# A six-layer transformer stack on eight cores: another order of the second tile's steps in the last three layers, and the down products taken in parts

## The chip, the cores and the metric

The program runs on one Trainium2 chip, the same code on 8 cores, each with an eighth of the batch. The metric is device time in microseconds (us) of the slowest core. TensorE is called PE in the rows (its weight loads PEld), VectorE DVE, ScalarE ACT, GpSimd POOL, and SyncE, which issues the DMAs, SP.

## The reference, cut to what matters

Six layers are added to a running `x` one after another; the change touches the last two of them, written as three steps in the kernel (block attention, its gated feed-forward, and the look-up-table feed-forward).

```python
x = x + _L1_attn_ref(_layernorm(x), ...)   # block attention and its gated FFN
x = x + _L1_ffn_ref(_layernorm(x), ...)    # FFN whose weights come from a table of 16 values
...
# inside _L1_attn_ref, blocks of 4 tokens, 16 heads of 16:
h = rmsnorm(x, attn_norm_w); qkv = bitlinear(h, qkv_w)   # activations rounded to 8 bits per row
q, k = apply_rope(q), apply_rope(k)
attn = softmax(causal(q @ k.T * HD**-0.5)); ctx = attn @ v
x1 = x + bitlinear(ctx, o_w)
hn = rmsnorm(x1, ffn_norm_w); gate, val = split(hn @ ffn_up_w.T)
return x1 + bitlinear(silu(gate) * val, ffn_down_w)
# inside _L1_ffn_ref, 688 inner columns:
h = silu(x @ gate.T) * (x @ up.T); return h @ down.T
```

## The kernel before

Each core has 256 tokens (8 sequences of 32) of width 256, held as two tiles of 128 tokens, tile 0 and tile 1. Weights are loaded and prepared long before the end; in the last 70 us there is no transfer but the store of the result. The class `Tail` writes these last three layers as one program per engine: for each engine a list of steps such as `att["scores"](0, 0)`, `ffn["gated"](1, 1)` or `last["down"](0, 0)`. The first number is the tile; `att` is `block_attention`, `ffn` is `block_ffn`, `last` is `lut_ffn`. Nothing reorders the steps: each engine takes its list from top to bottom, and between engines there are only semaphores. So a step that waits holds up everything that is written below it on its engine, whichever tile that belongs to. The two tiles use different buffers and different banks of PSUM, and the lists interleave them so that one tile can work while the other waits.

The path of one tile through the steps:

- Attention. VectorE `norm` (L2223 to L2227) gives the mean square and the normalised tile; GpSimd `square_root` (L2205) takes the power -1/2 of it; VectorE `rms_quantise` (L2233, then the helper `quantise`, L1989 to L1995) rounds to integers `bl_hr`; TensorE `turn_h` transposes them (L2345); ScalarE `take_hq` (L2001) copies them out of PSUM; TensorE `project` (L2352); ScalarE `take_qkv` (L2316, L2318) makes `bl_R`; VectorE `rotate` (L2243 to L2248); TensorE `shift` (L2360) moves keys and values to the neighbouring tokens; GpSimd `own_score` (L2210) and VectorE `scores` (product L2256, sum L2260, mask L2262, maximum L2264, subtraction L2266); ScalarE `exponential` (L2322); VectorE `weights` (L2272 to L2276); GpSimd `own_value` (L2214) and VectorE `weigh` (L2285 to L2291); VectorE `context_quantise` makes `bl_cr`; TensorE `turn_c` and `output` (L2366, L2372) with ScalarE `take_cq` between them; VectorE `residual` (L2301).
- Gated feed-forward. ScalarE `square`, VectorE `mean_square` (L2411), GpSimd `root` (L2403), VectorE `norm` (L2415), TensorE `turn_h` (L2461), ScalarE `take_h`, VectorE `hT_rest`; TensorE `ups`, 12 products of 512 columns, 6 for the gate and 6 for the value; ScalarE `silu`; VectorE `gated` (product L2425, then `quantise` to `bf_gr`, then L2428); TensorE `turn_g` (L2475), ScalarE `take_g` (L2001), TensorE `down` (L2481); VectorE `residual` (L2433, L2436 and the statistics L204 to L208).
- Last feed-forward. GpSimd `root` (L214), VectorE `norm` (L225), TensorE `turn_x` (L2575), ScalarE `take_x`, VectorE `xT_rest`; TensorE `gates` and `ups`, 12 products of 344 columns each; ScalarE `silu`; VectorE `gated` (L2545, `lf_h`); TensorE `turn_h` (L2596, 6 transposes); ScalarE `take_h` in three parts (4 chunks, 1, 1; L2567); VectorE `hT_rest` in the same three parts; TensorE `down`, 18 products of 256 columns over 6 chunks (3 for each, since every fp32 product is split in a head and a rest: L196, L197, L198 of `split_product`); VectorE `add` (L2550), and the store.

## Time and profile before

| what | us |
|---|---|
| median of the three runs shown (486.70, 499.05, 509.14) | 499.05 |
| profiled execution, its own time | 489.05 |
| its span, slowest core (core 2) | 486.9 |
| spans of the eight cores | 481.2 to 486.9 |
| TensorE busy in the span | 393.7 (81%) |
| VectorE busy | 329.1 (68%) |
| ScalarE busy | 241.6 (50%) |
| GpSimd busy | 162.3 (33%) |

The busy shares are of the whole span. The part that the change touches begins at about 419 us of it and lasts to the end; there the trace is read stretch by stretch. All starts are counted from the first instruction of the core.

### The profile page before, as it was taken

Reading aid. Unit: us, or ns where it says so; the run is one execution under the profiler, and the core shown is the slowest. Engines: PE = TensorE matmul, PEld = TensorE weight load, DVE = VectorE, ACT = ScalarE, POOL = GpSimd, SP = SyncE. Lnnn points to the kernel's source line nnn. Section 1 sums busy time; section 2 is a strip of 40 time slices with the busy share of each in tenths; the row PEclk is TensorE's granted clock in tenths of the full one; section 3 lists DMA queues with packets and bytes.
Section 4 is the critical chain, followed back from the end, with each engine's and each line's share of the span. In section 5 each row is a group of like instructions: output and inputs, shape, how many; then the busy total and the mean of one; then the engine's idle time right before and its main releaser. Section 6 shows DMA issues by size and latency. Waiting matters only on the chain.

```text
span 486.9 us, 6951 instructions; the slowest of 8 cores (481.2 to 486.9 us)
## 1 busy us (share of the span) xinstructions
PE 393.7 (81%) x2425; PEld 296.8 (61%) x2425; DVE 329.1 (68%) x746; ACT 241.6 (50%) x489; POOL 162.3 (33%) x219
## 2 busy tenths in 40 slices
PE   0599876887899799969887898998877998565686
PEld 0598543454766676656666797986644675434475
DVE  0899999798866689749626556446769843676432
ACT  0687475777756456614545454444347854023120
POOL 0353538545923067910001131115534531110000
PEclk9999899799999999989897999999999999966688
DMA  8993320000040024120049743539513400000000
GB/s 225 343 341 123 129 87 1 1 1 1 8 166 0 2 77 120 15 78 0 1 128 281 214 134 99 172 120 214 140 43 90 87 0 1 0 1 0 1 0 22
DMA packets 8642, 42.20 MB, mean 87 GB/s; under 512 B 2592, under 2 KB 3360, under 8 KB 5664
## 3 DMA queue, kind: packets, MB, share of 16 engines
q1 hardware_dynamic: 8176, 41.37, 28.7%
q10 hardware_dynamic: 432, 0.40, 0.3%
q8 instruction: 19, 0.31, 0.3%
q14 instruction: 15, 0.12, 0.1%
HBM read 40.32 MB, written 1.44 MB: 86 GB/s over the span
## 4 chain that ended last, share of the span: by engine, by line
PE 43%; DVE 31%; ACT 10%; issue 8%; DMA 5%; POOL 1%; ACTq 1%; DVEq 0%; SPq 0%; POOLq 0%
PE ps L196 8%; PE ps L198 6%; PE ps L197 6%; PE ps L809 5%; DVE lu_pair L361 4%; DMA ex_loaded<-L_experts 3%; PE ps L1948 3%; DVE kn_sums L1019 2%; DVE lut_weights L361 2%; DMA lu_index<-L_idx 2%; PE ps L1345 2%; ACT l1x_prob L728 2%; DVE l0x_prob L654 2%; DVE lu_bit L325 2%; DVE ex_h L1651 2%
## 5 line engine op out<-in xcount | busy, mean ns | idle before, releaser
L1011 ACT ACTIVATE kn_squares<-ps 128x512 f32<-128x512 f32 (+1 forms) x68 | 40.5, 598 | 21.0 <-PE ps L198 16.1
L1019 DVE TENSOR_REDUCE kn_sums<-kn_squares 128x4 f32<-128x512 f32 (+1 forms) x68 | 42.0, 675 | 8.1 <-ACT kn_squares L1011 8.1
L172 POOL TENSOR_TENSOR ex_rest<-ex_loaded,ex_head 128x256 fp32r<-128x256 f32 x36 | 28.0, 806 | 48.4 <-ACT ex_head L1507 47.9
L789 PE MATMUL ps<-ctxT,QO 128*128 128x257 f32 x128 | 36.4, 419 | 1.2 <-ACT QO L1920 0.6
L214 POOL TENSOR_TENSOR rstd_all<-veps_all,minus_half 128x1 f32<-128x1 f32 x12 | 7.1, 591 | 85.9 <-DVE veps_all L208 85.8
L344 POOL TENSOR_SCALAR lu_pair<-lu_low_bit,lu_difference,lu_table 128x536 f32<-128x536 int32 x18 | 21.2, 1183 | 30.8 <-DVE lu_pair L361 30.8
L196 PE MATMUL ps<-kn_wk_head,kn_ctx_head 128*128 128x512 f32 (+1 forms) x68 | 29.8, 439 | 2.0 <-ACT kn_squares L1011 1.0
L789 PEld LDWEIGHTS ps<-ctxT,QO 128*128 128x128 f32 x128 | 23.4, 200 | 8.4 <-issue 3.8
L197 PE MATMUL ps<-kn_wk_rest,kn_ctx_head 128*128 128x512 f32 (+1 forms) x68 | 26.8, 394 | 0.0
L198 PE MATMUL ps<-kn_wk_head,kn_ctx_rest 128*128 128x512 f32 (+1 forms) x68 | 26.8, 394 | 0.0
L1117 POOL TENSOR_TENSOR sa_rsin<-sa_qk,sin 128x256 f32<-128x256 f32 (+1 forms) x20 | 14.3, 758 | 33.6 <-ACT sa_qk L1245 33.6
L728 ACT ACTIVATE l0x_prob<-ps,l0x_nb 128x257 f32<-128x257 f32 x32 | 14.9, 474 | 21.2 <-DVE l0x_nb L647 21.2
L728 ACT ACTIVATE l1x_prob<-l1x_prob,l1x_nb,rq 128x257 f32<-128x257 f32 x32 | 18.9, 592 | 10.4 <-DVE l1x_nb L637 10.4
L196 PE MATMUL ps<-ex_head,ex_xT_head 128*128 128x384 f32 x64 | 23.8, 372 | 0.2 <-DVE ex_xT_rest L172 0.2
L172 POOL TENSOR_TENSOR sa_wqkv_rest<-sa_wqkv_loaded,sa_wqkv_head 128x256 fp32r<-128x256 f32 x20 | 17.7, 914 | 17.5 <-ACT sa_wqkv_head L890 17.5
L196 PEld LDWEIGHTS ps<-kn_wk_head,kn_ctx_head 128*128 128x128 f32 (+1 forms) x68 | 12.3, 181 | 17.6 <-issue 9.8
L361 DVE COPY_PREDICATED lu_pair<-lu_bit,lu_pair 128x536 f32<-128x536 int32 x24 | 20.0, 835 | 4.4 <-ACT lu_pair L337 2.6
L172 DVE TENSOR_TENSOR ex_hT_rest<-ps,ex_hT_head 128x384 fp32r<-128x384 f32 x16 | 8.9, 558 | 20.6 <-ACT ex_hT_head L1675 20.6
L198 PE MATMUL ps<-ex_head,ex_xT_rest 128*128 128x384 f32 x64 | 22.1, 346 | 0.0
L197 PE MATMUL ps<-ex_rest,ex_xT_head 128*128 128x384 f32 x64 | 22.1, 345 | 0.0
L337 ACT ACTIVATE lu_pair<-lu_low_bit,lu_table,lu_difference 128x536 f32<-128x536 int32 x24 | 19.5, 828 | 2.6 <-DVE lut_weights L361 2.6
L1641 ACT ACTIVATE ex_sg<-ps 128x384 f32<-128x384 f32 x16 | 7.7, 490 | 21.5 <-PE ps L198 21.5
(333 smaller groups left out, 1137.0 us busy)
## 6 DMA issues: line engine op xcount, KB each, us to landing
ex_loaded<-L_experts SPq DMA_DIRECT2D x8, 1152.0 KB, 6.6
l1x_rkr<-key_norm_scratch SPq DMA_DIRECT2D x32, 128.5 KB, 3.2
sa_wqkv_loaded<-L_wqkvT SPq DMA_DIRECT2D x1, 2560.0 KB, 26.3
s_wo<-L_Wo SPq DMA_DIRECT2D x1, 2048.0 KB, 20.3
sa_wo<-L_woT SPq DMA_DIRECT2D x1, 2048.0 KB, 9.8
lw_wo<-L_Wo SPq DMA_DIRECT2D x1, 2048.0 KB, 20.4
l1q_wq<-L_WqT SPq DMA_DIRECT2D x1, 2048.0 KB, 9.8
s_wqT<-L_WqT SPq DMA_DIRECT2D x1, 1536.0 KB, 13.6
```

Of the source, the lines that this page charges most:

```text
L172: return eng.tensor_tensor(rest.bitcast(F32R), src, head, ALU.subtract)
L196: eng.matmul(out, r[0][0], r[1][0], start=start, stop=False)
L197: eng.matmul(out, r[0][0], r[1][1], start=False, stop=False)
L198: return eng.matmul(out, r[0][1], r[1][0], start=False, stop=stop)
L337: eng.activation(self.value(c, v), self.low_of(c), ACT.Identity, bias=self.table[:, 2 * v:2 * v + 1], scale=self.diff[:, v:v + 1]).then_in ...
L344: eng.tensor_scalar(self.value(c, v), self.low_of(c), self.diff[:, v:v + 1], self.table[:, 2 * v:2 * v + 1], ALU.mult, ALU.add).then_inc(s ...
L361: eng.copy_predicated(self.value(c, to), self.bit_of(c, bit), self.value(c, other)).then_inc(self.chosen, 1)
L728: eng.activation(prob[p][:, g, :], src, ACT.Exp, bias=nb[p][:, g:g + 1], scale=scale, accum_out=sums[p][:, g:g + 1]).then_inc(sm["exp"], 1)
L789: eng.matmul(ps[:, g, 0:CS], q, ctxT, start=not masked, stop=True).then_inc(sm["scored"], 1)
L809: mm = eng.matmul(ps[:, TL, D:2 * D], Y[t][:, h, :], Bw[:, h, :], start=(h == lo), stop=(h == hi - 1))
L1011: eng.activation(self.squares[n % self.RING][0:m, :], self.pl.ps[0:m, self.BANKS[n % 2], :], ACT.Square).then_inc(s["squared"], 1)
L1019: eng.tensor_reduce(self.sums[0:m, c, a * GQ:(a + 1) * GQ], self.squares[n % self.RING][0:m, :].rearrange("p (h d) -> p h d", h=GQ), AX.X, ...
```

## The change

Nothing is computed otherwise; every instruction of before is there once. What changes is the order on three engines, and two steps are cut so that their halves can stand apart.

- `scores` is cut in three: `scores` keeps the product, `score_sums` has the sum over the head, `maxima` the mask, maximum and subtraction. For tile 0 VectorE now has `scores`(0), `norm`(1), `score_sums`(0), `rms_quantise`(1), `maxima`(0), `weights`(0).
- On GpSimd `square_root`(1) stands ahead of `own_value`(0).
- `gated` of `ffn` is cut in `gated` (the product) and `gated_quantise`. Between the two of tile 0 VectorE now has the attention's `residual`(1).
- `last["xT_rest"](0)` stands ahead of `ffn["gated"](1)`.
- TensorE's `ups` of `ffn` is cut in `gates` and `ups`; for tile 1 the transposes `last["turn_x"](0)` stand between them. `last["gates"](0)` stands ahead of `ffn["turn_g"](1)`, and `last["ups"](0)` is cut in its two halves with `ffn["down"](1)` between them.
- `last["down"]` takes a range of chunks and waits for each of the three parts of `hT_rest` only where it first needs it. `down`(0) is cut after three chunks, with `turn_h`(1) between.

```diff
@@ block_attention, vector
+        def score_sums(t, p):
+            a = s["att"]
+            n = t * ATT
             eng.wait_ge(a, n + 1)
             eng.wait_ge(s["own_score"], t + 1)
             eng.tensor_reduce(sc[p][:, :, :], prod[p][:, :, :, :], AX.X, ALU.add).then_inc(a, 1)
+
+        def maxima(t, p):
...
@@ block_ffn, vector
             eng.tensor_tensor(g[p][:, :], bank(t, 1), sg[p][:, :], ALU.mult).then_inc(s["g"], 1)
+
+        def gated_quantise(t, p):
             eng.wait_ge(s["g"], t + 1)
...
@@ lut_ffn, tensor
-        def down(t, p):
-            eng.wait_ge(s["hT_rest"], 3 * t + 3)
-            for c in range(NC):
+        def down(t, p, lo=0, hi=NC):
+
+            for c in range(lo, hi):
+                for n, part in enumerate(parts):
+                    if c == part[0].start:
+                        eng.wait_ge(s["hT_rest"], 3 * t + n + 1)
...
@@ Tail, gpsimd
         att["root"](1)
+        att["square_root"](1)
         att["own_value"](0, 0)
-        att["square_root"](1)
@@ Tail, tensor
         last["ups"](1, 1)
-        last["down"](0, 0)
+        last["down"](0, 0, 0, 3)
         last["turn_h"](1, 1)
+        last["down"](0, 0, 3)
         last["down"](1, 1)
```

The lists are read most easily in the order of the instructions. First VectorE at the start of the attention layer; the digit behind `bl_sc`, `bl_sx` or `bl_h` is the tile, and `bl_rs` and `x` here are tile 1's.

```order
-L2260 TENSOR_REDUCE bl_sc0_288<-bl_prod0_276 128x64
-L2262 TENSOR_TENSOR bl_sc0_288<-bl_sc0_288,bl_bmask_242 128x64
-L2264 TENSOR_REDUCE bl_mx0_292<-bl_sc0_288 128x16
-L2266 TENSOR_TENSOR bl_sx0_290<-bl_sc0_288,bl_mx0_292 128x64
 L2223 SCALAR_TENSOR_TENSOR bl_rs2_267<-rstd_all_53,mv_all_52 128x1
 L2226 TENSOR_SCALAR bl_rs2_267<-bl_rs2_267 128x1
 L2227 TENSOR_SCALAR x1_265<-x_sb_49,mv_all_52,rstd_all_53 128x256
-L2272 TENSOR_REDUCE bl_sum0_294<-bl_sx0_290 128x16
-L2274 RECIPROCAL bl_inv0_296<-bl_sum0_294 128x16
-L2276 TENSOR_TENSOR bl_sx0_290<-bl_sx0_290,bl_inv0_296 128x64
+L2264 TENSOR_REDUCE bl_sc0_288<-bl_prod0_276 128x64
 L2233 SCALAR_TENSOR_TENSOR bl_h1_279<-x1_265,bl_rs2_267,bl_norm_240 128x256
```

Between tile 1's `norm` and its rounding (which begins with L2233) there now stands only the sum of tile 0's scores; mask, maximum, subtraction and weights of tile 0 come behind the rounding.

Next TensorE in the last layer, in the change, from the end of `ups`(1) on; `lf_hT0` is tile 0's input of the down products, `lf_h1` what `turn_h`(1) transposes. Before, rows 875 and 876 stood behind row 885.

```order
872 L196 MATMUL ps<-lf_head_238,lf_hT0_head_334 128x256
873 L197 MATMUL ps<-lf_rest_239,lf_hT0_head_334 128x256
874 L198 MATMUL ps<-lf_head_238,lf_hT0_rest_335 128x256
875 L2612 MATMUL ps<-ident_50,lf_h1_341 128x128 x5
876 L2612 MATMUL ps<-ident_50,lf_h1_341 48x128
877 L196 MATMUL ps<-lf_head_238,lf_hT0_head_334 128x256
878 L197 MATMUL ps<-lf_rest_239,lf_hT0_head_334 128x256
```

The transposes of tile 1 moved ahead of nine of the 18 down products of tile 0.

Last TensorE around `ffn["turn_g"](1)`, as pieces of the difference; `bf_gr1` is what it transposes, `bf_gT1` the input of `ffn["down"](1)`, `lf_xT0` that of the last layer's gate and up products of tile 0.

```order
-L2575 MATMUL ps<-ident_50,lf_xn0_328 128x128 x2
-L2475 MATMUL ps<-ident_50,bf_gr1_321 128x128 x4
 L196 MATMUL ps<-lf_head_238,lf_xT0_head_330 128x344
 L197 MATMUL ps<-lf_rest_239,lf_xT0_head_330 128x344
...
-L2481 MATMUL ps<-bl_wd_225,bf_gT1_323 128x256 x4
+L2490 MATMUL ps<-ident_50,bf_gr1_321 128x128 x4
 L196 MATMUL ps<-lf_head_238,lf_xT0_head_330 128x344
 L197 MATMUL ps<-lf_rest_239,lf_xT0_head_330 128x344
...
+L2496 MATMUL ps<-bl_wd_225,bf_gT1_323 128x256 x4
```

The 12 gate products stood between `turn_g`(1) and `down`(1); now they stand ahead of `turn_g`(1), and 6 of the 12 up products stand between the two.

## Rows read from the trace of the kernel before

**Rows 1.** Timeline of all engines, 419 to 426 us: start, duration, engine, line, [idle before <-releaser]
```profile
419.50 0.96 DVE L2256 TENSOR_TENSOR bl_prod<-ps,bl_R 128x768 f32<-128x768 f32 x1
...
422.56 0.26 ACT L2322 ACTIVATE bl_sx<-bl_sx 128x64 f32<-128x64 f32 x1 [8.71 <-DVE bl_sx L2266]
...
423.96 0.62 POOL L2214 TENSOR_TENSOR bl_prod<-bl_R,bl_sx 128x256 f32<-128x256 f32 x1 [3.90 <-DVE bl_sx L2276]
424.54 0.55 POOL L2205 TENSOR_TENSOR bl_rs<-bl_rs,minus_half 128x1 f32<-128x1 f32 x1
425.19 0.48 DVE L2233 SCALAR_TENSOR_TENSOR bl_h<-x,bl_rs,bl_norm 128x256 f32<-128x256 f32 x1 [1.31 <-POOL bl_rs L2205]
```
**Rows 2.** Timeline, 429 to 431 us, where `rotate`(1) begins
```profile
429.93 0.47 ACT L2318 ACTIVATE bl_R<-ps,bl_fac 128x256 f32<-128x256 f32 x1
430.43 0.69 DVE L2243 TENSOR_TENSOR bl_rc<-bl_R,bl_cos 128x512 f32<-128x512 f32 x1
```
**Rows 3.** Timeline, 446 to 450 us, around `gated`(0) of the gated feed-forward
```profile
446.41 0.69 DVE L2425 TENSOR_TENSOR bf_g<-ps,bf_sg 128x512 f32<-128x512 f32 x1 [1.99 <-PE ps L198]
...
447.09 0.39 PE L2372 MATMUL ps<-bl_wo,bl_cqT 128*128 128x256 bf16 x2 [0.57 <-ACT bl_cqT L2001]
...
448.71 0.47 DVE L2301 SCALAR_TENSOR_TENSOR x<-ps,bl_fac,x 128x256 f32<-128x256 f32 x1
...
448.78 0.73 PE L2475 MATMUL ps<-ident,bf_gr 128*128 128x128 f32 x4 [1.30 <-DVE bf_gr L1995]
...
449.93 0.67 ACT L2001 ACTIVATE bf_gT<-ps,minus_magic 128x512 bf16<-128x512 f32 x1
```
**Rows 4.** Timeline, 461 to 471 us, from `turn_g`(1) to the last layer's `gates`(1)
```profile
461.89 0.66 PE L2475 MATMUL ps<-ident,bf_gr 128*128 128x128 f32 x4 [2.17 <-DVE bf_gr L1995]
...
465.43 1.04 PE L2481 MATMUL ps<-bl_wd,bf_gT 128*128 128x256 bf16 x4
...
468.46 0.88 DVE L2545 TENSOR_TENSOR lf_h<-ps,lf_sg 128x688 f32<-128x688 f32 x1
...
469.71 0.44 PE L2575 MATMUL ps<-ident,lf_xn 128*128 128x128 f32 x2 [1.36 <-DVE lf_xn L225]
...
471.08 0.43 PE L196 MATMUL ps<-lf_head,lf_xT_head 128*128 128x344 f32 x1 [0.28 <-DVE lf_xT_rest L172]
```
**Rows 5.** Chain that ended last: start, time on the chain, one product of 344 columns each
```profile
465.05 0.29 PE ps L197
...
472.29 0.16 PE ps L196
```
**Rows 6.** Windows of TensorE: stretch, length, busy (count), granted clock, DMA share, GB/s
```profile
449.30:452.60 3.30, 1.67 (x8) 0.50 0.00 0
...
463.00:466.20 3.20, 3.20 (x15) 0.50 0.00 0
466.40:478.20 11.80, 10.17 (x69) 1.00 0.00 0
...
480.00:483.30 3.30, 2.94 (x14) 0.50 0.00 0
```
**Rows 7.** Timeline, 474 to 485 us, from `down`(0) and `gated`(1) of the last layer to the last addition
```profile
474.97 0.28 PE L196 MATMUL ps<-lf_head,lf_hT_head 128*128 128x256 f32 x1
...
475.24 0.87 DVE L2545 TENSOR_TENSOR lf_h<-ps,lf_sg 128x688 f32<-128x688 f32 x1 [2.37 <-PE ps L198]
...
476.02 0.28 PE L196 MATMUL ps<-lf_head,lf_hT_head 128*128 128x256 f32 x1
...
477.37 0.88 PE L2596 MATMUL ps<-ident,lf_h 128*128 128x128 f32 x6
...
478.28 0.91 ACT L2567 ACTIVATE lf_hT_head<-ps 128x512 fp32r<-128x512 f32 x3 [4.25 <-PE ps L2596]
...
480.36 0.58 PE L196 MATMUL ps<-lf_head,lf_hT_head 128*128 128x256 f32 x1 [2.11 <-DVE lf_hT_rest L172]
...
484.32 0.42 DVE L2550 TENSOR_TENSOR x_sb<-ps,x_sb 128x256 f32<-128x256 f32 x1 [4.02 <-PE ps L198]
```
**Rows 8.** Groups of VectorE by form, 478 to 484 us: busy, mean ns | idle before
```profile
L172 DVE TENSOR_TENSOR lf_hT_rest<-ps,lf_hT_head 128x512 fp32r<-128x512 f32 x1 | 0.7, 692 | 1.3 <-ACT lf_hT_head L2567 1.3
```

More of the change, by code:

```diff
@@ L2260, in scores @@
             eng.tensor_reduce(sc[p][:, :, :], prod[p][:, :, :, :], AX.X, ALU.add).then_inc(a, 1)
+        def maxima(t, p):
+            a = s["att"]
+            n = t * ATT
             eng.wait_ge(a, n + 2)
@@ L2302, in residual @@
                                      op0=ALU.mult, op1=ALU.add).then_inc(s["x1"], 1)
-        return dict(norm=norm, rms_quantise=rms_quantise, rotate=rotate, scores=scores, weights=weights, weigh=weigh,
+        return dict(norm=norm, rms_quantise=rms_quantise, rotate=rotate, scores=scores, score_sums=score_sums, maxima=maxima, weights=weights, weigh=weigh,
                     context_quantise=context_quantise, residual=residual)
@@ L2438, in residual @@
             tile_stats(pl, eng, t)
-        return dict(mean_square=mean_square, norm=norm, hT_rest=hT_rest, gated=gated, residual=residual)
+        return dict(mean_square=mean_square, norm=norm, hT_rest=hT_rest, gated=gated, gated_quantise=gated_quantise, residual=residual)
     def scalar(eng):
@@ L2462, in turn_h, with half, gates @@
             mm.then_inc(s["hturned"], 1)
-        def ups(t, p):
-            eng.wait_ge(s["hT_rest"], t + 1)
-            for n, sem in enumerate((s["gate"], s["val"])):
-                for k in range(KC):
-                    mm = split_product(eng, bank(t, n), [x[:, k, :] for x in hT[p]], [x[:, k, n * I:(n + 1) * I] for x in up],
-                                       k == 0, k == KC - 1)
-                mm.then_inc(sem, 1)
+        def half(t, p, n, sem):
+            for k in range(KC):
+                mm = split_product(eng, bank(t, n), [x[:, k, :] for x in hT[p]], [x[:, k, n * I:(n + 1) * I] for x in up],
+                                   k == 0, k == KC - 1)
+            mm.then_inc(sem, 1)
+        def gates(t, p):
+            eng.wait_ge(s["hT_rest"], t + 1)
+            half(t, p, 0, s["gate"])
+        def ups(t, p):
+            half(t, p, 1, s["val"])
         def turn_g(t, p):
@@ L2482, in down @@
             mm.then_inc(s["down"], 1)
-        return dict(turn_h=turn_h, ups=ups, turn_g=turn_g, down=down)
+        return dict(turn_h=turn_h, gates=gates, ups=ups, turn_g=turn_g, down=down)
     return Stage(gpsimd=gpsimd, vector=vector, scalar=scalar, tensor=tensor)
@@ L2576, in turn_x, with half_products @@
             mm.then_inc(s["xturned"], 1)
-        def half_products(t, p, a, sem):
-            for m in range(2):
+        def half_products(t, p, a, sem, halves=(0, 1)):
+            for m in halves:
                 for k in range(KC):
@@ L2655, in vector @@
         att["norm"](1, 1)
+        att["score_sums"](0, 0)
+        att["rms_quantise"](1, 1)
+        att["maxima"](0, 0)
         att["weights"](0, 0)
-        att["rms_quantise"](1, 1)
         att["weigh"](0, 0)
@@ L2663, in vector @@
         att["scores"](1, 1)
+        att["score_sums"](1, 1)
+        att["maxima"](1, 1)
         ffn["norm"](0, 0)
@@ L2670, in vector @@
         att["residual"](1, 1)
+        ffn["gated_quantise"](0, 0)
         ffn["mean_square"](1, 1)
@@ L2675, in vector @@
         last["norm"](0, 0)
+        last["xT_rest"](0, 0)
         ffn["gated"](1, 1)
-        last["xT_rest"](0, 0)
+        ffn["gated_quantise"](1, 1)
         ffn["residual"](1, 1)
@@ L2733, in tensor @@
         ffn["turn_h"](0, 0)
+        ffn["gates"](0, 0)
         ffn["ups"](0, 0)
@@ L2739, in tensor @@
         ffn["turn_h"](1, 1)
+        ffn["gates"](1, 1)
+        last["turn_x"](0, 0)
         ffn["ups"](1, 1)
-        last["turn_x"](0, 0)
+        last["gates"](0, 0)
         ffn["turn_g"](1, 1)
-        last["gates"](0, 0)
+        last["ups"](0, 0, (0,))
         ffn["down"](1, 1)
-        last["ups"](0, 0)
+        last["ups"](0, 0, (1,))
         last["turn_x"](1, 1)
```

10 lines of the change are left out of this document (6 added, 4 removed).

## Prediction

> **What bounds the kernel now.** The change begins at 419 us, so I read only what follows, and first the timeline of all engines. In this part no engine is full. The two tiles hand work from TensorE to ScalarE to VectorE and back, and the end is set by one chain through both tiles. What matters is each idle time that stands on that chain, and the speed of TensorE in the long runs of products.
>
> Idle times first. VectorE waits 1.31 us for GpSimd's inverse root before tile 1's rounding [rows 1]. TensorE waits 2.17 us for tile 1's rounded gate [rows 4]. It waits 2.11 us for the last tile's `hT_rest`, and the end follows behind 18 products [rows 7].
>
> Then the clock. The granted clock is not constant here: 0.50 in 463.0 to 466.2 and in 480.0 to 483.3, which is 1.2 GHz, and 1.00 (2.4 GHz) in 466.4 to 478.2 [rows 6]. One product of 344 columns takes 0.29 us of the chain at the lower level and 0.16 at the upper [rows 5]. Both low stretches follow a pause of TensorE: 2.17 us ahead of 461.89 and 2.11 us ahead of 480.36 [rows 4, 7]. The pause of 1.36 us before 469.71 was followed by no fall [rows 4, 6], but the one of 1.30 us before 448.78, in a thin stretch, was: 0.50 from 449.3 on [rows 3, 6]. So a pause over 2 us has cost the clock, and one of 1.3 us may or may not.
>
> **The change part by part.** I move along the chain and count each term as a shift of everything behind it; minus is earlier.
>
> A. *Attention, VectorE and GpSimd.* GpSimd's power for tile 1 (0.55) stands behind `own_value`(0) (423.96, 0.62), and that waits for tile 0's weights [rows 1]. In the new order `norm`(1) follows the product that begins at 419.50, so its input for GpSimd is there at about 420.9, `own_value`(0) is no longer ahead of it, and the power is done at about 421.4. VectorE gets to tile 1's rounding only after product, `norm`(1) and the sum of scores. Product, sum, mask, maximum and subtraction together filled 419.50 to 422.5, where the exponential begins [rows 1]; with `norm`(1) (0.7) in and the three small ones (0.7) out, the rounding comes at about 422.3 and waits for nothing. The 1.31 us go. What is late next: `norm`(1) stood between tile 0's subtraction and its weights and hid the exponential. Now VectorE waits there for 0.26 us of ScalarE [rows 1] plus two handoffs of some 0.04: +0.33. GpSimd's `own_value`(0) now runs beside `weigh`(0), which needs it only at its second instruction. The rounding is 425.19 - 422.3 = 2.9 us earlier, of which `take_hq`(1) loses some 0.4 because it stands behind the exponential on ScalarE. `rotate`(1) began at 430.43, when both `bl_R` was ready (429.93 + 0.47 = 430.40) and VectorE free [rows 2]. In the new order `bl_R` is ready near 427.9, and VectorE, which comes 1.0 earlier, is the one that decides. So A = -1.31 + 0.33 = -1.0. Bounds: -1.31, if the exponential is hidden after all, and -0.4, if `own_value`(0) (0.62) and VectorE's product beside it held each other up for its whole length.
>
> On that last point the rows of before are silent: `own_value`(0) ran 423.96 to 424.58 while VectorE was idle [rows 1]. The Trainium skill (SBUF — State Buffer, "Who interferes with whom", and the reading of its diagram) says that VectorE and GpSimd share one pair of ports, held by whoever starts first for a whole instruction, and that a VectorE instruction takes part only in a fast mode or with two inputs in SBUF; `weigh`'s first product has one input in PSUM. By that rule the hold-up would be nothing at this product and A stays at -1.0; by a lock that takes every instruction A would be -0.4.
>
> B. *Gated product of tile 0.* VectorE's product ends at 447.10, and tile 1's `residual` now comes before the rounding. It waits for the output product, which runs 447.09 to 447.48 [rows 3]: 0.40 idle, then 0.47 less the usual overlap. Rounding and `turn_g`(0) are 0.85 later. Part of it was slack: `turn_g` ended at 449.51, but ScalarE was in tile 1's `square` and took the result only at 449.93 [rows 3], 0.42 late. Now `square`(1) is done before. If the longer pause makes the four transposes run at the lower level, they take some 0.35 more. B = +0.85 - 0.42 = +0.4 to +0.75; I take +0.5. The gain for tile 1's norm buys nothing, since its transposes stand behind `down`(0) on TensorE in both orders.
>
> C. *Tile 1's gate, TensorE.* Two transposes now stand between the gate and value products of tile 1. Two cost 0.44 at the upper level [rows 4]: +0.45. In exchange tile 0's 12 gate products of the last layer can start right behind the value products, in a time in which TensorE waited 2.17 us for `bf_gr` [rows 4]. Before, `down`(1) came 465.4 - 461.9 = 3.5 us behind `turn_g`(1), because 12 products stood between, nine of them at 0.29 [rows 4 to 6]. Now 6 stand between: 6 x 0.16 = 1.0, and ScalarE's `take_g` decides, 0.7 (transposes) + 0.7 (copy, as in [rows 3]) = 1.4. That is -2.1. The four products of `down`(1) took 1.04 at the lower level and should take 0.6 at the upper one, since the pause that preceded the fall is now filled: -0.4. C = +0.45 - 2.1 - 0.4 = -2.1 (rounded). If the clock is low here nevertheless, the 12 gate products take 3.4 us and delay `turn_g`(1) by what they exceed the 2.2: C is then about 0.
>
> D. *The wide products of tile 1.* From `down`(1) the chain is residual, statistics, root, `gated`(0) at 468.46, norm, `turn_x`(1) at 469.71, and `gates`(1) at 471.08 [rows 4]; its order is unchanged. But TensorE has less to do meanwhile: only 6 up products (1.0 us) are left behind `down`(1), so its pause before `turn_x`(1) grows from 1.36 to 2.5 us: `down`(1) now begins at 461.9 + 0.45 + 1.4 = 463.7, its four products (0.4 of issue) and the six (1.0) end at 465.1, and `turn_x`(1) comes at 469.7 - 2.1 = 467.6. Both pauses over 2 us were followed by a stretch of some 3.2 us at the lower level [rows 6]. Three us of dense products at half speed hold 10 products in place of 19: 3.0 x (1 - 0.16/0.29) = +1.35. I take D = +1.4; the bounds are 0 and 24 x 0.13 = +3.1.
>
> E. *The last transposes.* `lf_h` of tile 1 is ready at 475.24 + 0.87 = 476.1, but `turn_h`(1) began at 477.4 behind `down`(0) [rows 7]: -1.3. What is late next: VectorE's list still has tile 0's `add` ahead of `hT_rest`(1), and `add` now waits for the nine products that moved behind the transposes. They took 476.02 to 477.44, 1.4 us [rows 7]. ScalarE's first copy and the other two need 0.91 + 0.04, after which `hT_rest` began; now VectorE is held for 1.4 + 0.4 (the addition), 0.9 later. The down products now need only the first of the three parts, which takes 0.69 [rows 8]: it was done at 478.28 + 0.91 + 0.04 + 0.69 = 479.9, and the products began at 480.36: -0.4. E = -1.3 + 0.9 - 0.4 = -0.8.
>
> F. *The last 18 products.* They took 480.36 to 484.3 = 3.95 us, 3.3 of them at 0.50 [rows 6, 7]. The same 18 of tile 0 took 474.97 to 477.4, 2.4 us, at 1.00 [rows 6, 7]. The pause before them shrinks from 2.11 to about 0.4 + 0.7 + 0.1 = 1.2 us, under the 1.36 that was followed by no fall. F = -1.5; if the clock falls all the same, 0.
>
> Sum: -1.0 + 0.5 - 2.1 + 1.4 - 0.8 - 1.5 = -3.5 us. The profiled execution took 489.05, so 485.5. The median of the runs shown is 499.05, 2.0% above the profiled execution, and I carry the same difference over: 499.05 - 3.5 = 495.5. This is 0.7%, inside the 2% that a measurement of this kernel tells about from no change.
>
> **The rivals.**
>
> 1. *The clock holds in D too.* For it: the pause of 1.36 us. Against it: both pauses over 2 us. Then D is 0: -4.9, and with every bound on the good side -5.4: 493.9.
>
> 2. *The clock takes back what the order gains.* It falls in D and also before the last 18 products (F = 0). For it: the fall behind the pause of 1.30 us. The sum is -2.0: 497.1.
>
> 3. *Slower.* One mechanism, TensorE's clock in the last layer: with its work packed earlier and longer pauses between, the lower level lies over C, D and F at once. Then C is 0, D +3.1, F 0, and the nine down products ahead of `turn_h`(1) take 1.9 us in place of 1.05 (474.97 to 476.02 [rows 7]) and make E -0.1: -1.0 + 0.5 + 0 + 3.1 - 0.1 + 0 = +2.5: 501.6. It decides once C and F are both lost: the other terms then sum to -1.0 + 0.5 - 0.1 = -0.6, and five wide products at 0.29 (5 x 0.13) make up for it. Against it: the pause of 2.17 us that preceded the fall at 463 is filled with products in the new order, so the level should be high through C.
>
> 4. *The change does nothing at the end.* The gains in A and C lie ahead of a chain through the other tile that I have not seen, and only E counts: -0.8: 498.3. Against it: at each point of the chain I looked at what else its step waits for.
>
> **How the numbers follow.** Forecast (-2.6 to -4.4) 0.5; rival 1 (to -5.4) 0.15; rival 2 with rival 4 (-2.6 to 0) 0.27; rival 3 0.05; beyond -5.4 0.03. The forecast's own range is 494.6 to 496.5 on the scale of the median. The three runs themselves lie from 486.70 to 509.14, so a median of a few runs may fall at the scale of the profiled execution, 485.5, as well as at 495.5. The low end is the lowest run less the better bound, 486.7 - 4.7 = 482; the high end is the median with rival 3's loss, less what 2 in 10 leave out: 501. Faster by over 2% would need 10 us, twice the sum of all good bounds: 0.05. Slower by over 2% is four times rival 3: 0.02. Within 2%: 0.93.
>
> **What would show it.** In the profile of the changed kernel VectorE's wait of 1.31 for GpSimd is gone and one of 0.3 for ScalarE's exponential is there (A). VectorE waits 0.4 for the output product between gated product and residual (B). `down`(1) begins 1.4 us behind `turn_g`(1) and not 3.5 (C). The granted clock in the gate and up products of tile 1 is 0.50 for some 3 us (D). `hT_rest`(1) waits for `add`(0), 0.9 us behind ScalarE's copies (E). The last 18 products take 2.4 us at 1.00 (F). A wide-product run wholly at 1.00 would prove D wrong; last products at 0.50 would prove F wrong; a `rotate`(1) that waits for `bl_R` would prove A wrong.

## The result, and the profile after

| what | before | changed |
|---|---|---|
| median of six runs each, us | 499.46 | 494.61 |
| lowest and highest of them | 486.25 to 509.14 | 491.48 to 505.53 |
| ratio changed to before, of the runs that count as undisturbed | | 1.0136, 95% interval 1.0069 to 1.0204 |
| profiled execution, its own time | 489.05 | 494.00 |
| its span, slowest core | 486.9 (core 2) | 491.9 (core 0) |

By its ratio the change costs 1.4%, where the forecast was a gain of 0.7% (495.5 us). By the medians it gains 4.9 us. Both cannot be the work of the change, and this section and the experiments are mostly about which is. The ratio counts a run as undisturbed when neither die of the chip (cores 0 to 3, cores 4 to 7) lags the other and its time is near the lowest, and that does not notice when both dies, or a pair of cores in each, run at a lower clock.

The view of all cores of the changed kernel shows it at once. Each row is a core, its span and its mean granted TensorE clock.

```profile
core 0: 491.9 us, clock 0.878
core 1: 488.9 us, clock 0.873
core 2: 482.0 us, clock 0.928
core 3: 477.1 us, clock 0.943
core 4: 480.0 us, clock 0.940
core 5: 477.4 us, clock 0.943
core 6: 476.5 us, clock 0.939
core 7: 480.8 us, clock 0.936
```

Cores 0 and 1 have a clock near 0.88 and end 6.9 us or more behind all others. The other six end at 476.5 to 482.0, where the eight cores of before ended at 481.2 to 486.9 with clocks of 0.92 to 0.94. In the windows of TensorE (stretch, length, busy, granted clock, DMA share, GB/s) of core 0, and under it of core 4, the loss stands far ahead of the last layers:

```profile
0.00:200.00 200.00, 163.48 (x977) 0.95 0.29 99
200.00:400.00 200.00, 181.58 (x1151) 0.82 0.36 111
...
270.00:380.00 110.00, 103.49 (x533) 0.81 0.44 135
```

```profile
0.00:200.00 200.00, 162.41 (x977) 0.97 0.30 99
200.00:400.00 200.00, 176.26 (x1205) 0.96 0.36 111
```

Between 200 and 400 us core 0 is granted 0.82, core 4 0.96, and the changed order begins behind that, at 429.58 us of core 0. I call a core held when its mean clock over the whole kernel is under 0.91, and free otherwise. To read the change I use the stretch from the first score product of tile 0 to the last addition, which every core has: 419.50 to 484.32 = 64.8 us before [rows 1, 7], 429.58 to 489.31 = 59.7 us now. The rows of the changed kernel below are of core 0, its slowest, and answer to those of before in their order.

Attention, timeline of all engines, against [rows 1] and [rows 2]:

```profile
429.58 0.96 DVE L2256 TENSOR_TENSOR bl_prod<-ps,bl_R 128x768 f32<-128x768 f32 x1
...
430.94 0.65 POOL L2205 TENSOR_TENSOR bl_rs<-bl_rs,minus_half 128x1 f32<-128x1 f32 x1 [0.80 <-DVE bl_rs L2226]
...
432.22 0.48 DVE L2233 SCALAR_TENSOR_TENSOR bl_h<-x,bl_rs,bl_norm 128x256 f32<-128x256 f32 x1
...
434.72 0.26 ACT L2330 ACTIVATE bl_sx<-bl_sx 128x64 f32<-128x64 f32 x1 [10.79 <-DVE bl_sx L2274]
...
435.01 0.26 DVE L2280 TENSOR_REDUCE bl_sum<-bl_sx 128x16 f32<-128x64 f32 x1 [0.32 <-ACT bl_sx L2330]
...
435.85 0.96 DVE L2293 TENSOR_TENSOR bl_prod<-ps,bl_sx 128x768 f32<-128x768 f32 x1
435.89 0.62 POOL L2214 TENSOR_TENSOR bl_prod<-bl_R,bl_sx 128x256 f32<-128x256 f32 x1 [4.31 <-DVE bl_sx L2284]
...
437.12 0.47 ACT L2326 ACTIVATE bl_R<-ps,bl_fac 128x256 f32<-128x256 f32 x1
...
439.20 0.68 DVE L2243 TENSOR_TENSOR bl_rc<-bl_R,bl_cos 128x512 f32<-128x512 f32 x1
```

The wait of 1.31 us at L2233 is gone and one of 0.32 for the exponential has come. `rotate`(1) begins 9.62 us behind the first product in place of 10.93. `bl_R` had been ready for 1.6 us by then, so `rotate`(1) does not wait for it.

Gated product of tile 0, against [rows 3]:

```profile
455.48 0.69 DVE L2433 TENSOR_TENSOR bf_g<-ps,bf_sg 128x512 f32<-128x512 f32 x1 [2.30 <-PE ps L198]
...
456.60 0.48 DVE L2309 SCALAR_TENSOR_TENSOR x<-ps,bl_fac,x 128x256 f32<-128x256 f32 x1 [0.43 <-PE ps L2380]
...
458.64 1.11 PE L2490 MATMUL ps<-ident,bf_gr 128*128 128x128 f32 x4 [2.08 <-DVE bf_gr L1995]
...
459.79 0.69 ACT L2001 ACTIVATE bf_gT<-ps,minus_magic 128x512 bf16<-128x512 f32 x1 [1.86 <-PE ps L2490]
```

VectorE waits 0.43 ahead of the residual. ScalarE takes the transposes 0.04 after their end, no longer 0.4, but the four transposes take 1.11 in place of 0.73.

From tile 1's rounded gate to the last layer's wide products, against [rows 4]:

```profile
471.89 0.66 PE L2490 MATMUL ps<-ident,bf_gr 128*128 128x128 f32 x4 [0.59 <-DVE bf_gr L1995]
...
473.35 0.61 PE L2496 MATMUL ps<-bl_wd,bf_gT 128*128 128x256 bf16 x4
...
475.73 0.87 DVE L2560 TENSOR_TENSOR lf_h<-ps,lf_sg 128x688 f32<-128x688 f32 x1
...
476.98 0.44 PE L2590 MATMUL ps<-ident,lf_xn 128*128 128x128 f32 x2 [2.08 <-DVE lf_xn L225]
...
478.35 0.43 PE L196 MATMUL ps<-lf_head,lf_xT_head 128*128 128x344 f32 x1 [0.28 <-DVE lf_xT_rest L172]
```

`down`(1) begins 1.46 us behind `turn_g`(1) in place of 3.54. TensorE's pause before `turn_x`(1) is 2.08, longer than the 1.36 of before.

The windows of TensorE in the last layer, against [rows 6]:

```profile
463.00:468.80 5.80, 5.00 (x13) 0.50 0.01 3
469.50:489.20 19.70, 15.64 (x106) 1.00 0.02 7
...
486.80:489.30 2.50, 2.48 (x18) 1.00 0.16 52
```

The first row is the gate and value products of tile 1 in the gated feed-forward, which run at the lower level on this core. From 469.5 to the end the clock is at the upper of its two levels without a break, over the pause of 2.08 too. Before it fell twice in that part.

The end, against [rows 7]:

```profile
482.51 0.88 DVE L2560 TENSOR_TENSOR lf_h<-ps,lf_sg 128x688 f32<-128x688 f32 x1 [2.38 <-PE ps L198]
...
483.44 0.88 PE L2612 MATMUL ps<-ident,lf_h 128*128 128x128 f32 x6
...
484.35 0.91 ACT L2582 ACTIVATE lf_hT_head<-ps 128x512 fp32r<-128x512 f32 x3 [3.05 <-PE ps L2612]
...
485.61 0.42 DVE L2565 TENSOR_TENSOR x_sb<-ps,x_sb 128x256 f32<-128x256 f32 x1 [2.23 <-PE ps L198]
485.95 1.07 DVE L172 TENSOR_TENSOR lf_hT_rest<-ps,lf_hT_head 128x512 fp32r<-128x512 f32 x3
...
486.69 0.38 PE L196 MATMUL ps<-lf_head,lf_hT_head 128*128 128x256 f32 x1 [1.12 <-DVE lf_hT_rest L172]
...
489.31 0.42 DVE L2565 TENSOR_TENSOR x_sb<-ps,x_sb 128x256 f32<-128x256 f32 x1 [2.29 <-PE ps L198]
```

The transposes begin as soon as `lf_h` is there. ScalarE has copied by 485.26, VectorE is then held by the addition and turns to `hT_rest` at 485.95. The last 18 products take 2.6 us in place of 3.95.

### The profile page after: what moved, and what is told of

Same layout as the page of the kernel before. It is cut to its first block, busy times and chain, and to the rows that moved or that the text cites. A ratio compares the mean times of both kernels' runs of the same rounds, so it can differ in the third digit from the quotient of the medians.

```text
span 491.9 us, 6950 instructions; the slowest of 8 cores (476.5 to 491.9 us)
## 1 busy us (share of the span) xinstructions
PE 412.0 (84%) x2424; PEld 313.6 (64%) x2425; DVE 327.2 (67%) x746; ACT 240.5 (49%) x489; POOL 160.0 (33%) x219
## 3 DMA queue, kind: packets, MB, share of 16 engines
HBM read 40.32 MB, written 1.44 MB: 85 GB/s over the span
## 4 chain that ended last, share of the span: by engine, by line
PE 52%; DVE 27%; ACT 9%; issue 7%; DMA 2%; ACTq 1%; POOL 1%; DVEq 0%; SPq 0%; POOLq 0%
PE ps L196 9%; PE ps L197 8%; PE ps L198 8%; PE ps L809 5%; DVE lu_pair L361 4%; PE ps L1948 4%; DVE kn_sums L1019 2%; DVE lut_weights L361 2%; PE ps L1345 2%; DMA lu_index<-L_idx 2%; DVE lu_bit L325 2%; PE ps L789 2%; PE ps L1804 2%; ACT l1x_prob L728 2%; PE ps L1662 2%
## 5 line engine op out<-in xcount | busy, mean ns | idle before, releaser
L789 PE MATMUL ps<-ctxT,QO 128*128 128x257 f32 x128 | 39.0, 443 | 0.6 <-ACT QO L1920 0.6
L789 PEld LDWEIGHTS ps<-ctxT,QO 128*128 128x128 f32 x128 | 25.1, 214 | 8.4 <-issue 4.2
L196 PE MATMUL ps<-ex_head,ex_xT_head 128*128 128x384 f32 x64 | 26.5, 414 | 0.2 <-DVE ex_xT_rest L172 0.2
L197 PE MATMUL ps<-ex_rest,ex_xT_head 128*128 128x384 f32 x64 | 24.6, 384 | 0.0
L198 PE MATMUL ps<-ex_head,ex_xT_rest 128*128 128x384 f32 x64 | 24.5, 383 | 0.0
```

Of the source, the lines that this page charges most:

```text
L196: eng.matmul(out, r[0][0], r[1][0], start=start, stop=False)
L197: eng.matmul(out, r[0][0], r[1][1], start=False, stop=False)
L198: return eng.matmul(out, r[0][1], r[1][0], start=False, stop=stop)
L789: eng.matmul(ps[:, g, 0:CS], q, ctxT, start=not masked, stop=True).then_inc(sm["scored"], 1)
```

## The experiments

Two theories stood against each other. X: the change shortens its own stretch by 5 us, and whole times differ by which cores are held, which is chance. Y: the changed order costs time. Later a third came up, Z: the change gains in its stretch but draws more cores to the lower clock. Fifteen measurements were made, of eleven kernels. Whole times say something only together with the clocks of their cores. Single steps are read from the traces of all eight cores, and there nearly all repeat within 0.02 us where the clock is the same. The stretch as a whole does not: its median over the eight cores was 59.8, 58.8, 58.3 and 59.5 us in four traces of the one changed kernel, since the clock falls at other places on other cores. So a difference of a stretch by 1 us shows nothing alone, and a part of the change is judged by its own steps.

**First set: both kernels again, one part undone, and one wait moved.**

The kernel before against itself (`before_again`), without an edit:

> The kernel before, unchanged, timed against itself, to see how far whole times of one program scatter. Theory X (the difference of whole times comes from cores whose TensorE clock is held down long before the last layers, by chance in a run): the time from the first score product of tile 0 to the last addition stays at about 64.8 us on most cores, and some runs have cores with a mean granted clock under 0.90 that end 8 us or more later than the others. Theory Y (the changed order costs time): every run of this kernel has all cores near 0.93, and all its times lie within 2 us of 487.

Median 498.74 us of 7 runs (496.90 to 509.90); in the profiled one cores 2 to 5 had clocks of 0.87 to 0.88 and ended at 491.5 to 496.0, the other four 479.5 to 485.3. The stretch was 64.2 us (median of cores). No run of the 18 of this kernel on this chip had all cores free, so the unchanged kernel scatters in this way by itself, and Y lost its first support.

The changed kernel again (`after_again`), without an edit:

> The changed kernel, unchanged. Theory X: the stretch from the first score product of tile 0 to the last addition is 59.8 us on most cores (5.0 less), cores with a clock of 0.92 or more end at 476 to 482 us against 481 to 487 of before, and the whole time is above that only where a core is held at a lower clock. The ratio over runs without held cores is 0.990. Theory Y: the whole time is 1% or more above that of before also where no core is held at a lower clock.

Median 498.92 of 8 runs against 500.49 of 11 of before. The stretch was 58.8 us, 1.0 less than the 59.8 expected. Cores not held ended at 474.9 to 483.4. The ratio over runs without held cores could not be formed, as there were none.

`add_behind`: VectorE's addition of tile 0 moved behind `hT_rest`(1).

```diff
-        last["add"](0, 0)
         last["hT_rest"](1, 1)
+        last["add"](0, 0)
```

> The change, with VectorE's add of tile 0 behind hT_rest of tile 1 in the last layer. If hT_rest(1) is held by the add, which waits for the nine down products that stand behind the transposes, then the last 18 products begin 0.7 to 0.9 us sooner and the stretch from the first score product to the last addition is 59.0 us in place of 59.8. Rival: the part of down(0) behind the transposes is still running on TensorE when hT_rest is ready, so that only 0.3 us are gained.

On all eight cores the time from `lf_h`(1) to the last addition was 6.15 us in place of 6.79: 0.64 less, a little under the 0.7 to 0.9 expected and well over the rival's 0.3. Core 2, timeline:

```profile
478.07 0.88 DVE L2560 TENSOR_TENSOR lf_h<-ps,lf_sg 128x688 f32<-128x688 f32 x1 [2.37 <-PE ps L198]
...
479.91 0.91 ACT L2582 ACTIVATE lf_hT_head<-ps 128x512 fp32r<-128x512 f32 x3 [3.06 <-PE ps L2612]
...
480.85 1.08 DVE L172 TENSOR_TENSOR lf_hT_rest<-ps,lf_hT_head 128x512 fp32r<-128x512 f32 x3 [1.91 <-ACT lf_hT_head L2582]
...
481.60 0.38 PE L196 MATMUL ps<-lf_head,lf_hT_head 128*128 128x256 f32 x1 [0.47 <-DVE lf_hT_rest L172]
```

VectorE now waits for ScalarE and for nothing else, and TensorE's pause is down to 0.47. Median of 7 runs 493.62, each with at least one pair of cores held.

`no_late`: `down`(0) whole ahead of `turn_h`(1), and one wait for all of `hT_rest`.

```diff
+            eng.wait_ge(s["hT_rest"], 3 * t + 3)
             for c in range(lo, hi):
-                for n, part in enumerate(parts):
-                    if c == part[0].start:
-                        eng.wait_ge(s["hT_rest"], 3 * t + n + 1)
...
-        last["down"](0, 0, 0, 3)
+        last["down"](0, 0)
         last["turn_h"](1, 1)
-        last["down"](0, 0, 3)
```

> The change with the last part undone: down(0) whole ahead of turn_h(1), all of hT_rest waited for. From lf_h(1) to the last addition 9.1 us as before in place of 6.8, the last 18 products at 0.50 for some 3 us; the stretch is 62.1 us. If the clock does not fall there with the new order ahead of it, 60.6 us.

The second case came on six of eight cores: 7.75 us from `lf_h`(1) to the last addition, the clock staying high before the last products, and 9.26 on the other two. Core 0 is one of the six, timeline:

```profile
472.36 0.39 PE L196 MATMUL ps<-lf_head,lf_hT_head 128*128 128x256 f32 x1 [2.11 <-DVE lf_hT_rest L172]
...
475.00 0.43 DVE L2565 TENSOR_TENSOR x_sb<-ps,x_sb 128x256 f32<-128x256 f32 x1 [2.69 <-PE ps L198]
```

The pause of 2.11 is back as it was before, yet the 18 products take 2.6 us. Before the change the clock fell behind this pause on 20 of 24 cores, here on 2 of 8, and those are the two on which it had fallen in tile 1's wide products as well (8.3 us from `lf_h`(0) to `lf_h`(1)). So the last part of the change is worth 0.95 where the clock holds, and 2.5 where it would have fallen; and that the clock now seldom falls there is already the work of what stands ahead. The stretch was 58.9 and not 60.6, since the clock was also high over `turn_g`(0) on seven cores and in steps ahead of it. 495.24 us (2 runs, both with held cores).

**Second set: undoing the other parts.**

`add_behind_res`: `add_behind`, and tile 1's residual again behind the rounding of tile 0.

```diff
-        att["residual"](1, 1)
         ffn["gated_quantise"](0, 0)
+        att["residual"](1, 1)
```

> The change with add(0) behind hT_rest(1), and with the attention's residual(1) behind the rounding of tile 0's gated product again, as before the change. Theory: of the new waits this one costs 0.78 us from the gated product to the rounded tile (2.61 against 1.83), and nothing gives it back, so 1.83 stands there again; but ScalarE's copy is then held by square(1), so from the rounding to down(0) it takes 2.4 us whatever the clock. The stretch is 57.5 us, 0.6 to 0.8 less than with the add moved alone. Rival: the clock falls later or sooner and the gain drowns.

From gated product to rounded tile 1.83 again, from there to `down`(0) 2.42 on every core. The stretch was 58.0 us, against 58.3 of `add_behind`; the gain is there in its stage and smaller in the sum, since the clock differs between. Median of 6 runs 487.69 against 490.37 of before (14 runs), ratio 0.9891, interval 0.9818 to 0.9964.

`no_att`: the first part undone.

```diff
         att["scores"](0, 0)
-        att["norm"](1, 1)
         att["score_sums"](0, 0)
-        att["rms_quantise"](1, 1)
         att["maxima"](0, 0)
+        att["norm"](1, 1)
         att["weights"](0, 0)
+        att["rms_quantise"](1, 1)
...
-        att["square_root"](1)
         att["own_value"](0, 0)
+        att["square_root"](1)
```

> The change with its first part undone (scores whole ahead of norm(1), square_root(1) behind own_value(0)). Theory: only the time from the first score product of tile 0 to that of tile 1 answers: 16.1 us in place of 14.8, VectorE waits 1.31 us for GpSimd again, and all later stages are as in the change, so the stretch is 1.3 longer. Rival: VectorE's head start is lost later, and the stretch changes by under 0.5.

16.11 us on all eight cores, as before, and the wait of 1.31 at L2233 is back. Stretch 60.6 us. The first part is worth 1.32 us in its own step, and every later step has the times of the change at the same clock, so it is not taken back. 491.45 us (2 runs; the lower one, 485.97, has no held core).

`no_mid`: TensorE's middle part and `xT_rest`(0) as before.

```diff
         ffn["gates"](1, 1)
-        last["turn_x"](0, 0)
         ffn["ups"](1, 1)
-        last["gates"](0, 0)
+        last["turn_x"](0, 0)
         ffn["turn_g"](1, 1)
-        last["ups"](0, 0, (0,))
+        last["gates"](0, 0)
         ffn["down"](1, 1)
-        last["ups"](0, 0, (1,))
+        last["ups"](0, 0)
...
-        last["xT_rest"](0, 0)
         ffn["gated"](1, 1)
         ffn["gated_quantise"](1, 1)
+        last["xT_rest"](0, 0)
```

> The change with turn_x(0), gates(0), ups(0) and xT_rest(0) back where they stood before. Theory: from turn_g(1) to down(1) 3.5 to 3.8 us in place of 1.45, from down(1) to lf_h(0) 2.7 to 3.0 in place of 2.4, from the first up product of tile 1 to its gated product 5.6 with or without the two transposes; the stretch is 2.4 to 2.6 us longer. The clock is at 0.50 for part of gates(0). Rival: the clock stays high there and only 1.0 us is lost.

From `turn_g`(1) to `down`(1) 3.48 to 3.85 on five cores and 2.41 on the three where the clock did not fall; to `lf_h`(0) another 2.61 to 3.10. Stretch 61.7, 2.2 longer. From tile 1's first gate product to its gated product the median is 5.58 us without the two transposes and 5.64 with them (32 cores of the change), but these medians mix clocks. Where the clock was at 0.50 for all of it, it is 5.60 without them (four cores here) and 6.02 with them (core 1 of `no_att`, core 4 of `add_behind_res`): they cost 0.42 there. On most cores of the change the clock had risen before the last of these products, which hid the cost. 485.83 us (5 runs, no held core in any), ratio 0.9931, interval 0.9899 to 0.9964, against 490.37 of before.

`long_pause`: both halves of `ups`(0) ahead of `down`(1), so that TensorE has nothing left behind it.

```diff
-        last["ups"](0, 0, (0,))
+        last["ups"](0, 0)
         ffn["down"](1, 1)
-        last["ups"](0, 0, (1,))
```

> The change with both halves of ups(0) ahead of down(1), so that TensorE has nothing to do from down(1) to turn_x(1). If the length of the pause decides over the clock in tile 1's wide products, its pause grows from 2.1 to over 3 us and from lf_h(0) to lf_h(1) most cores take 8.3 us in place of 6.8. Rival: the clock is high there because TensorE was busy for long before, and 6.8 stays. down(1) comes some 0.5 later in both.

On all eight cores 8.13 to 8.32 us from `lf_h`(0) to `lf_h`(1). Core 0, timeline:

```profile
466.07 0.44 PE L2590 MATMUL ps<-ident,lf_xn 128*128 128x128 f32 x2 [3.03 <-DVE lf_xn L225]
...
473.13 0.87 DVE L2560 TENSOR_TENSOR lf_h<-ps,lf_sg 128x688 f32<-128x688 f32 x1 [3.91 <-PE ps L198]
```

and its window of TensorE and the other engines (granted clock third from the end):

```profile
467.50:471.00 3.50, 3.50 (x13) 3.50 (x14) 1.08 (x3) 0.65 (x4) 0.00 (x0) 0.55 0.00 0
```

With a pause of 3.03 in place of 2.08 the clock falls every time, as the forecast had it for D, and costs 1.4 to 1.5 us. `down`(1) comes 2.39 us behind `turn_g`(1) in place of 1.44, 0.95 later and not 0.5. 489.37 us (2 runs; the lower one, 484.62, has no held core).

**Third set: whole times once more, and single edits.**

The changed kernel (`after_third`), without an edit:

> The changed kernel, unchanged, once more for whole times. If this chip holds few cores at a lower clock, as in the second set, its runs without a held core lie at 481 to 487 us against 487.8 to 490.4 of before, ratio 0.990. If Theory Y (the changed order costs time) is right, the ratio is over 1.00 on such a chip too.

Median 495.47 of 8 runs against 499.40 of 12 of before. The ratio, formed as at first, was 1.0142 (0.9992 to 1.0291). The clocks of the single runs show why: on the side of before it rests on the three runs of 12 that had no held core (487.61, 489.14, 490.62), and all 8 of the changed kernel had some. A run of the changed kernel without a held core, of which the expectation spoke, did not occur, so this measurement does not decide between X and Y. Stretch 58.3 us.

`no_gate0`: the change with tile 1's residual behind the rounding (the edit of `add_behind_res` alone).

> The change with residual(1) of the attention behind the rounding of tile 0's gated product again, and nothing else. From the gated product to the rounded tile 1.83 in place of 2.61; from there to down(0) 2.42 whatever the clock, since ScalarE's square(1) comes later; all else as in the change, so the end is 0.35 to 0.78 sooner, 0.78 where the change has 2.43 and 0.35 where it has 1.98.

1.83 and 2.42 on every core, as expected; stretch 57.5 us, with the clock falling nowhere in tile 1's wide products. 494.36 us (4 runs, all with held cores).

`whole_wait`: down products wait once for all three parts.

```diff
+            if lo == 0:
+                eng.wait_ge(s["hT_rest"], 3 * t + 3)
             for c in range(lo, hi):
-                for n, part in enumerate(parts):
-                    if c == part[0].start:
-                        eng.wait_ge(s["hT_rest"], 3 * t + n + 1)
```

> The change with down waiting once for all three parts of hT_rest. From lf_h(1) to the last addition 6.79 + 0.37 = 7.2 us, if the first down product begins behind the third part; if the longer pause (1.5 us) makes the clock fall before the last 18 products, 8.5.

Both cases came: 7.18 on five cores (0.39 more) and 8.67 on three. The pause before the last products is 1.50 us here, 1.12 in the change. So the partial wait gives 0.39 and on some cores also keeps the clock. The three are again the cores on which it had fallen in tile 1's wide products (8.31 us from `lf_h`(0) to `lf_h`(1)); with the pause of 1.12 it stayed high also on the seven such cores of the change. 497.89 us (2 runs, each with two held pairs); ratio 1.0180, interval 1.0000 to 1.0359, which has the fault of the first.

`att_only`: only the first part.

> Only the first part of the change (attention on VectorE and GpSimd), all later steps in the order of before. From the first score product of tile 0 to that of tile 1 14.8 in place of 16.1; from lf_h(1) to the end 9.1 to 9.7 or 7.75 as before; the stretch is 1.3 us shorter than before, 62.9 or 63.5 at the same clocks.

14.78 in place of 16.10, as expected. The stretch was 61.4 us (60.9 to 63.9), 3.4 less than before and not 1.3: the rest came from the clock. On three cores it rose early in tile 1's gate and value products (4.5 to 4.7 us in place of 5.6), and behind the pause of 2.11 it fell before the last 18 products on four of eight cores, where before the change it did on 20 of 24. Why an earlier attention moves these falls is not shown. 497.10 us (4 runs, all with held cores).

**Fourth set: is it chance which cores are held?** Up to here not one of 22 runs of the changed kernel had all cores free, and 12 of 44 of before had. That could be theory Z. But nine of these 12 fell in the second set, in which the changed kernel did not run; in the two sets that had both it was 0 of 16 against 3 of 30.

The changed kernel (`after_4`), without an edit:

> The changed kernel, unchanged. Open: does it draw more cores to the lower clock (Theory Z), or is that chance (Theory X)? X: the share of pairs of cores held is the same as that of the kernel before on the same chip, within what 30 pairs allow, and the few runs without a held pair lie at 483 to 487 us, 4 to 5 under those of before. Z: over 1.5 times the share, and no run without.

Median 491.84 of 12 runs against 497.88 of 23; ratio 0.9893, interval 0.9842 to 0.9944. Five of the 12 runs had no held core: 481.63, 483.25, 485.08, 486.24, 487.81. Held were 8 of 48 pairs of cores.

`best_4` is `add_behind_res` once more:

> The change with the add behind hT_rest(1) and residual(1) behind the rounding, once more. X: free cores end at 477.5 (median) against 478.7 of the change and 483.4 of before; runs without a held pair at 482 to 486 us; the share of held pairs as that of before.

Median 486.59 of 6 runs, ratio 0.9814, interval 0.9755 to 0.9873. Three runs without a held core, 480.61 to 482.60.

The kernel before against itself (`before_4`):

> The kernel before against itself, as the measure of chance: ratio 1.000, free cores at 483.4, share of held pairs as in its own other runs on this chip.

Ratio 1.0005, interval 0.9955 to 1.0054; held were 29 of 144 pairs of the kernel before in this set, 20% against 17% of the change. Over the three sets (first, third and fourth) in which the two ran unchanged beside each other, 42 of 112 pairs were held with the change (38%) and 85 of 264 before (32%); set by set it was 20 of 32 against 41 of 72, 14 of 32 against 15 of 48, and 8 of 48 against 29 of 144. That is under the 1.5 times that Z asked for, and runs without a held core did come, so Z in that form is out. A small difference in the share cannot be told from chance with so few runs.

All runs of the four sets together, by the clock of the core and, for whole times, of the most held core of the run (the number of cores or runs in brackets; cores and runs under 0.86 are left out):

| | before | changed | `add_behind_res` |
|---|---|---|---|
| free cores, median span | 483.6 (460) | 478.5 (164) | 477.5 (84) |
| cores at 0.86 to 0.91 | 494.7 (153) | 489.4 (88) | 489.5 (12) |
| runs without a held core, median us | 490.0 (28) | 485.1 (5) | 482.6 (7) |
| runs whose most held core is at 0.86 to 0.91 | 499.3 (42) | 494.4 (23) | 493.2 (5) |

In each class the change is 4.9 to 5.3 us faster, 1.0 to 1.1%. The five runs of the change without a held core are all of the fourth set; the 16 of before in that set have a median of 490.2, so the difference is not one of chips. The first ratio of 1.0136 compared the low runs of before, 486.25 and 486.70 among them, with 491.48, 494.51 and 495.99 of the change, and in each of these three some pair of cores was held. The clocks of the two are not on record, but no run of before with a held core was under 495.0.

## Why the prediction was right or wrong, point by point

The median came out at 494.61 for 495.5 forecast, but the ratio went to the other side, and that no step of the prediction allowed for. Two steps failed, the step from the sum to the whole time and term D; A, B, C and E were each mis-sized by 0.2 to 0.5. That the median lies so near is in part luck: most runs of both kernels had held cores, so that both medians fell in the same class (499.3 and 494.4 in the table), and the stretch gained 5.3 us where the sum had 3.5.

The step from the sum to the whole time failed. I wrote that the median lies 2.0% above the profiled execution "and I carry the same difference over". I saw that 499.05 and 489.05 were the same program and did not ask what the 10 us were. They are held cores: runs with one end 9.3 us later (499.3 against 490.0), which is twice the effect to be measured. The prediction did say that a median of a few runs may fall near 485.5 as well as at 495.5, but it did not ask what follows when the two sides of a ratio differ in this. The forecast should have said that a ratio over few runs can have either sign, and that the spans of free cores are what to compare.

D failed as a value. I took +1.4, because both pauses over 2 us were followed by a lower clock. The pause grew to 2.08, not 2.5, and on 25 of 32 cores in the four traces of the unedited change the clock stayed high; on the other 7 `lf_h`(0) to `lf_h`(1) took 8.32 in place of 6.78. So the price was right (+1.54) and its frequency was not: the expected cost is 0.3. The rule behind it, "a pause over 2 us has cost the clock", was read on core 2 alone. Core 4 of the same trace has the same pause before its last products and no fall from 458.9 us on:

```profile
477.63 0.39 PE L196 MATMUL ps<-lf_head,lf_hT_head 128*128 128x256 f32 x1 [2.11 <-DVE lf_hT_rest L172]
...
458.90:480.20 21.30, 15.74 (x106) 1.00 0.02 6
```

(The second row is a window of TensorE.) So already before the change such a pause had cost the clock on some cores and not on others, and D should have been weighted. Rival 1, the clock holds in D, is what happened, with a stretch shortened by 5.1 us in the first pair of traces and 4.9 forecast for it. `long_pause` shows the fall on every core at 3.03 us. What decides on a core at 2.08 stays open.

A was right in mechanism, -1.31 in place of -1.0. The new wait of 0.32 came as forecast. What I missed is that the reordered small instructions overlap more: `norm`(1) begins 0.08 before the product ends, and the rounding 0.09 before the sum ends. Each small instruction that no longer follows the one it depends on gains about 0.1 us in this way, and together they gave back what the new wait took. The other end of its range, a lock between VectorE and GpSimd, did not occur: `own_value`(0) took 0.62 beside the product of 0.96, both as long as alone. By the rule cited from the Trainium skill (SBUF — State Buffer, "Who interferes with whom") nothing was to be expected there, and the trace agrees.

B was +0.8 in place of +0.5: 1.83 became 2.61, and the slack of 0.42 behind it did return, but on most cores the transposes then ran at the lower level (1.11 against 0.73) and took it back; from rounding to `down`(0) it is 2.44 with the clock low and 1.98 with it high. `no_gate0` shows that the step had no use: with it undone this part takes 4.25 us from the gated product to `down`(0), as before, and not 5.04.

C was -2.6 in place of -2.1. From `turn_g`(1) to `down`(1) 3.5 became 1.45, as forecast; to `lf_h`(0) 3.0 became 2.4, 0.2 more than forecast; and the two transposes, priced at 0.45, show as 0.05 in the medians. Their own price was right (0.42 at a clock of 0.50 throughout), but the clock rose before the end of that run of products and took it back. `no_mid` confirms the size.

E was -0.96 in place of -0.8 (7.75 to 6.79 where the clock held before too), with the addition in VectorE's way for 0.64, which `add_behind` took out; F was -1.4 in place of -1.5, from 20 of 24 cores before on which the clock fell. `no_late` confirms E (0.95 where the clock holds). F is right in size, but its cause is only in part the one given, the shorter pause. With 1.12 us the clock never fell (32 cores); with the pause of 2.11 back in `no_late` it fell on 2 of 8 and in `att_only` on 4 of 8, against 20 of 24 before. By these counts more than half of F came from the order ahead, by a way that no run here shows.

The sum of the measured terms is -1.3 + 0.8 - 2.6 + 0.3 - 1.0 - 1.4 = -5.2 us, and the stretch went from 64.8 (24 cores in three traces) to 59.5 (32 cores in four): -5.3. Rivals 2, 3 and 4 did not come: the clock never fell before the last 18 products, it stayed high through C, and the gains ahead of the end were all kept.

Three small sums of the prediction are off without changing it: rival 1 comes to 494.15 at -4.9 and to 493.65 at -5.4, where 493.9 stands; E in rival 3 is -0.8 + 0.85, about 0, where -0.1 stands; and the low end takes a bound of 4.7 that is none of those worked out.

## What to carry to other kernels

Read the spans and clocks of all cores before a ratio: where whole times scatter by more than the effect, compare the changed stretch core by core, or cores of the same clock. An order of steps is worth what the wait on the chain is worth, and each move should be followed to the next thing that its engine then waits for; here two of the moves brought new waits (0.64 us for an addition, 0.78 for a residual), and the kernel `add_behind_res`, which took these two back, is faster still (482.6 us against 485.1 in runs without a held core). Filling a pause of TensorE can pay twice, once for the wait and once for the clock behind it: with a pause of 1.12 us before the last products they never ran at the lower level, with 2.11 they mostly did before the change. But how often the clock falls behind a given pause has to be counted over many cores, since one core shows only one case.

## What the runs showed of the hardware that I had not expected

- Cores are held at a lower clock in pairs (0 and 1, 2 and 3, 4 and 5, 6 and 7), and not always a whole die. In the 155 executions whose clocks are on record, 186 pairs of 620 had both cores under 0.91 and none had only one; in 49 executions a single pair was held. In the profiled run of the change cores 0 and 1 were granted 0.82 and 0.81 on average from 200 to 400 us, cores 4 and 5 0.96 to 0.97. The Trainium skill (TensorE: Matmul & The Clock Gate, "Seeing it yourself") tells of a current limit at 13/16, that is 0.81, which takes a whole die. The window from 270 to 380 us of core 0 shows 0.81, but cores 2 and 3 of the same die ended at 482.0 and 477.1 with clocks of 0.928 and 0.943, so here the measurement says pairs. Mean clocks fell in steps, near 0.93, 0.88, 0.83 and 0.78, with median spans of 483.6, 494.7, 504.7 and 516.8 us before. What starts it stays open; no run here varied it.
- The same pause does not always cost the clock. Pauses of TensorE of 1.12 us before the last products never did (32 cores), 1.50 did on 3 of 8, and 2.11 on 20 of 24 before, 4 of 8 in `att_only` and 2 of 8 in `no_late`; before the wide products 1.36 never did (24 cores), 2.08 did on 7 of 32, and 3.03 on 8 of 8. Cores of one run differ.
- GpSimd's power of a 128x1 column took 0.65 us beside VectorE's `norm` and sum of scores in the changed kernel, on all eight cores, and 0.55 alone. Nothing waited for it.
